# Tile phases three tiles earlier, from tables that count half a batch: a two-layer-norm block with a mixture of experts

## The chip, the cores and the metric

The kernel runs on one core of a Trainium2 chip. The metric is the device time of one execution in microseconds (us). The core's engines are called PE (matrix multiplication), DVE (vector), ACT (scalar), POOL (GpSimd) and SP (which here only issues transfers); they run side by side, each in its own program order, and wait for one another through semaphores.

## What is computed

The input x is 8 batches of 512 tokens of 128 values. Two blocks follow each other, each added to x after a layer norm. The first is a linear recurrence over the tokens of a batch between two linear layers. The second sends each token to two of eight experts:

```python
x = x + _layernorm(_L0_attn_ref(_layernorm(x), W_in, b_in, W_out, b_out, decay, mix))
x = x + _layernorm(_L0_ffn_ref(_layernorm(x), gate_kernel, w0, w1, wo))

# _L0_attn_ref, for one batch
inp = mix * x + (1.0 - mix) * shifted          # shifted: the token before
h = relu(inp @ W_in.T + b_in)
state = state * decay + h_t                    # a scan over the 512 tokens
out = states @ W_out.T + b_out

# _L0_ffn_ref, for one token and each of its two experts e (top 2 of x @ gate_kernel)
y = (silu(x @ w0[e]) * (x @ w1[e])) @ wo[e]    # 128 -> 512 -> 128
out = sum of y * softmax weight over the two experts
```

## The kernel before

**Two kinds of work.** Batch work is done for a batch of 512 tokens: first norm, mixing, scan, second norm, third norm, gate, choice of two experts, and the place of each of the 1024 (token, expert) pairs in a table in memory, `expert_rows`, that has a region for each expert. Tile work is done for a tile of 128 rows of one expert's region. There are 71 tiles (`TILES`): 64 full ones and up to 7 that are partly filled. PE's part of a tile is a transposition (`turn_tile`, L1512), two layers of three 512-wide matmuls each (`two_layers`, L1517 to L1519), four transpositions (`turn_gated`, L1552) and the last layer (`last_layer`, L1568).

**Rows and results.** POOL sends a batch's rows to `expert_rows` with 8 indirect transfers, two for each quarter of the batch (`send_row(b, n)`, L411); n runs from 0 to 7. SP loads a tile's 128 rows from there (`load_tile`, L311 to L315) into a ring of 16. POOL also sends each tile's result to `pair_rows` (`send_y(t)`, L422); at the end SP loads these back per group of batches (`load_pairs`) for the last norm.

**Phases.** Which expert a tile belongs to isn't known ahead, so the tiles are given out in 7 phases (`PHASES`). When batch p has been counted (`count_i`, L905), DVE makes the table of phase p (`full_tiles` to `use_tiles`, L927 to L988) from the full tiles that batches 0 to p hold; phase p has the tiles 8(p-1) to 8p-1, the last phase all tiles from 48 on, the partly filled among them. Before the loads of a phase SP waits for its table and for all row sends of the batches up to p (L325 to L327), and in the last phase for the padding rows too.

**Order.** All engines follow one order that is written out by hand. A head does batches 0 to 2 whole and parts of batches 3 to 7. The main loop then has a slot for each tile t, in which PE runs `turn_tile(t)`, `two_layers(t-1)`, `turn_gated(t-2)` and `last_layer(t-3)`, ACT takes the result of tile t-4 (`take_y`, L607), and POOL sends it. Each slot also has one step s = t mod 8 of a round k = t // 8 of batch work (`a_slot`, in two or three parts per engine): the round's steps take batch k+4 through the scan, batch k+3 through the gate, and send the rows of batch k+2. POOL sends two rows in each of the steps 0 to 3. In round 0 of the loop batch 3 goes `times_w_out` (L1449, L1453), `sums2` (L817), the power on POOL (L399, L402), `residual` (L826), and batch 4 follows it in the same PSUM bank with `turn1` (L1434). The last norm (`sum_pairs` to `add_normed`) runs in the slots from 62 on and behind the loop, shared by DVE, ACT (`normalise4`, L621) and POOL (`one_over_sd`, `add_normed`).

## Time and profile before

| | |
|---|---|
| Runs | 311.62, 311.77, 311.84 us; median 311.77 |
| The profiled execution | 311.71 us; span from the first to the last instruction 309.9 us |
| PE busy | 251.9 us, 81% of the span |
| DVE, ACT, POOL busy | 206.7 us (67%), 181.9 us (59%), 175.7 us (57%) |
| Chain that ended last | PE 74%, DVE 9%, POOL 5%, DMA 5%, the rest 3% or less each |
| TensorE clock granted, mean | 0.900 of full speed |

The shares are means over three unlike stretches: a head of some 62 us in which the batches go one after another through all engines, the loop of 71 slots, and a tail of some 20 us behind the last matmul. What bounds each is read from the instructions in order of time in that stretch.

### The profile page before, as it was taken

Reading aid. Unit: us, or ns where it says so; the run is one execution under the profiler, and the core shown is the slowest. Engines: PE = TensorE matmul, PEld = TensorE weight load, DVE = VectorE, ACT = ScalarE, POOL = GpSimd, SP = SyncE. Lnnn points to the kernel's source line nnn. Section 1 sums busy time; section 2 is a strip of 40 time slices with the busy share of each in tenths; the row PEclk is TensorE's granted clock in tenths of the full one; section 3 lists DMA queues with packets and bytes.
Section 4 is the critical chain, followed back from the end, with each engine's and each line's share of the span. In section 5 each row is a group of like instructions: output and inputs, shape, how many; then the busy total and the mean of one; then the engine's idle time right before and its main releaser. Section 6 shows DMA issues by size and latency. Waiting matters only on the chain.

```text
span 309.9 us, 6818 instructions
## 1 busy us (share of the span) xinstructions
PE 251.9 (81%) x1615; PEld 214.6 (69%) x1615; DVE 206.7 (67%) x926; ACT 181.9 (59%) x439; POOL 175.7 (57%) x197
## 2 busy tenths in 40 slices
PE   0574444369999999999999999999999999999300
PEld 0241442257889888898889888888888888898300
DVE  3779799756587659549656946785653444889672
ACT  3575464416676865757674676566566666678501
POOL 7028377357327865874775687777333333558821
PEclk9996555567999999999999999999999999999855
DMA  5999511131121122113212211432332119020056
GB/s 154 187 381 305 142 53 54 43 79 44 40 67 45 44 63 77 46 53 86 65 44 73 68 45 59 105 110 86 81 85 68 51 35 412 29 79 15 0 152 186
DMA packets 27971, 29.56 MB, mean 95 GB/s; under 512 B 4538, under 2 KB 21148, under 8 KB 27936
## 3 DMA queue, kind: packets, MB, share of 16 engines
q1 hardware_dynamic: 22672, 20.04, 22.9%
q0 software_dynamic: 4544, 8.97, 9.0%
q8 instruction: 16, 0.26, 0.4%
q10 hardware_dynamic: 720, 0.13, 0.3%
q14 instruction: 19, 0.16, 0.2%
HBM read 17.53 MB, written 12.05 MB: 95 GB/s over the span
## 4 chain that ended last, share of the span: by engine, by line
PE 74%; DVE 9%; POOL 5%; DMA 5%; issue 3%; ACT 3%; POOLq 0%; SPq 0%; DVEq 0%; ACTq 0%
PE bank L1568 20%; PE bank L1519 11%; PE bank L1517 11%; PE bank L1518 11%; PE bank L1552 10%; POOL expert_rows L411 3%; PE bank L1512 3%; PE bank L1442 2%; PE bank L1469 2%; PE bank L1453 2%; DMA sb_early<-pair_rows 1%; DMA sb_x<-in_L_attn_x 1%; DVE sb_early L811 1%; PE bank L1462 1%; PE bank L1434 1%
## 5 line engine op out<-in xcount | busy, mean ns | idle before, releaser
L422 POOL DMA_INDIRECT pair_rows<-sb_y_rows,sb_y_pair x71 | 71.0, 1000 | 57.4 <-ACT sb_y_rows L607 38.3
L411 POOL DMA_INDIRECT expert_rows<-sb_row,sb_place x64 | 63.7, 995 | 30.8 <-issue 17.6
L1568 PE MATMUL bank<-sb_w_raw,sb_gatedT 128*128 x568 | 75.1, 275 | 0.3 <-ACT sb_gatedT L597 0.3
L1220 DVE TENSOR_TENSOR sb_w_raw<-bank,sb_w_raw 128x512 f32<-128x512 f32 x71 | 49.0, 690 | 33.7 <-PE bank L1519 23.4
L1568 PEld LDWEIGHTS bank<-sb_w_raw,sb_gatedT 128*128 128x128 f32 x568 | 69.0, 192 | 0.4 <-issue 0.4
L597 ACT ACTIVATE sb_gatedT<-bank 128x512 f32<-128x512 f32 x71 | 42.3, 596 | 35.3 <-PE bank L1552 35.1
L1517 PE MATMUL bank<-sb_w_parts,sb_x_hi 128*128 x142 | 62.9, 443 | 0.0
L1518 PE MATMUL bank<-sb_w_parts,sb_x_lo 128*128 x142 | 56.8, 400 | 0.0
L1519 PE MATMUL bank<-sb_w_parts,sb_x_hi 128*128 x142 | 56.8, 400 | 0.0
L592 ACT ACTIVATE sb_w_raw<-bank 128x512 f32<-128x512 f32 x71 | 42.6, 600 | 7.5 <-PE bank L1519 6.5
L1213 DVE TENSOR_TENSOR sb_x_lo<-bank,sb_x_hi 128x128 fp32r<-128x128 f32 x71 | 20.4, 287 | 36.5 <-ACT sb_x_hi L587 35.9
L1552 PE MATMUL bank<-sb_ident,sb_w_raw 128*128 128x128 f32 x284 | 43.3, 275 | 0.4 <-DVE sb_w_raw L1220 0.4
L587 ACT ACTIVATE sb_x_hi<-bank 128x128 fp32r<-128x128 f32 x71 | 19.7, 277 | 38.2 <-PE bank L1512 38.1
L1552 PEld LDWEIGHTS bank<-sb_ident,sb_w_raw 128*128 128x128 f32 x284 | 35.1, 141 | 9.2 <-DVE sb_w_raw L1220 0.5
L1519 PEld LDWEIGHTS bank<-sb_w_parts,sb_x_hi 128*128 128x128 f32 x142 | 27.2, 192 | 6.5
L1517 PEld LDWEIGHTS bank<-sb_w_parts,sb_x_hi 128*128 128x128 f32 x142 | 27.5, 194 | 4.8 <-issue 1.6
L1518 PEld LDWEIGHTS bank<-sb_w_parts,sb_x_lo 128*128 128x128 f32 x142 | 27.4, 193 | 3.2
L607 ACT ACTIVATE sb_y_rows<-bank,sb_y_weight 128x128 f32<-128x128 f32 x71 | 25.6, 363 | 0.0
L1512 PE MATMUL bank<-sb_ident,sb_taken_rows 128*128 128x128 f32 x71 | 20.0, 282 | 4.1 <-DMA sb_taken_rows<-expert_rows 4.1
L1442 PE MATMUL bank<-sb_early,sb_w_inT 128*128 128x512 f32 x16 | 12.2, 855 | 9.2 <-DVE sb_early L803 9.2
L261 POOL TENSOR_TENSOR sb_w_parts<-sb_w_raw,sb_w_parts 128x512 fp32r<-128x512 f32 x8 | 9.9, 1266 | 15.6 <-ACT sb_w_parts L554 15.6
L541 ACT ACTIVATE sb_row<-sb_x,sb_nm,sb_rs 128x128 f32<-128x128 f32 x32 | 14.3, 487 | 7.4 <-DVE sb_nm L766 7.4
(177 smaller groups left out, 348.9 us busy)
## 6 DMA issues: line engine op xcount, KB each, us to landing
sb_taken_rows<-expert_rows SPq DMA_DIRECT2D x71, 65.5 KB, 1.9
sb_w_raw<-in_L_ffn_w SPq DMA_DIRECT2D x2, 2048.0 KB, 14.8
sb_w_raw<-pair_rows SPq DMA_DIRECT2D x3, 1024.0 KB, 7.2
out_dram<-sb_x SPq DMA_DIRECT2D x3, 512.0 KB, 6.2
pair_rows<-sb_y_rows,sb_y_pair POOLq DMA_INDIRECT x71, 2.3
sb_x<-in_L_attn_x SPq DMA_DIRECT2D x4, 256.0 KB, 6.0
expert_rows<-sb_row,sb_place POOLq DMA_INDIRECT x64, 2.5
sb_early<-pair_rows SPq DMA_DIRECT2D x2, 512.0 KB, 3.9
```

What stands on the lines that cost most here:

```text
L411: pool.indirect_dma_start(expert_rows[:, :], bass.IndirectOffsetOnAxis(ap=place[b % ROWS][:, k, j:j + 1], axis=0), row[b % ROWS][:, j, :], ...
L422: pool.indirect_dma_start(pair_rows[:, :], bass.IndirectOffsetOnAxis(ap=y_pair[group % 2][:, t % PAIRS:t % PAIRS + 1], axis=0), y_rows[slo ...
L592: act.activation(silu[t % 2][:], p_l1[:], ACT.Silu).then_inc(c["silu"], 1)
L597: act.activation(gatedT[t % 2][:], p_gatedT[:], ACT.Copy).then_inc(c["gatedT"], 1)
L607: act.activation(y_rows[t % Y_SLOTS][:], p_y[t % 2][:, 0:D], ACT.Copy, scale=y_weight[group % 2][:, t % PAIRS:t % PAIRS + 1]).then_inc(c[" ...
L1220: dve.tensor_tensor(gated[t % 2][:], p_l2[:], silu[t % 2][:], ALU.mult).then_inc(c["gated"], 1)
L1512: pe.transpose(p_xeT[:, 0:P], taken_rows[:, t % RING, 0:D], ident[:]).then_inc(c["xeT_ps"], 1)
L1517: pe.matmul(to, x_hi, w_hi, start=True, stop=False)
L1518: pe.matmul(to, x_lo, w_hi, start=False, stop=False)
L1519: return pe.matmul(to, x_hi, w_lo, start=False, stop=True)
L1552: last = pe.transpose(p_gatedT[:, n * P:(n + 1) * P], gated[t % 2][:, n * P:(n + 1) * P], ident[:])
L1568: last = pe.matmul(p_y[t % 2][:, 0:D], gatedT[t % 2][:, n * P:(n + 1) * P], wo.rearrange("p o d -> p (o d)"), start=(n == 0), stop=(n == F ...
```

## The change

The phases begin three tiles earlier (`SHIFT = 3`): at tiles 0, 5, 13, 21, 29, 37 and 45. The table of phase p counts batches 0 to p-1 and the first half of batch p; PE makes that count with three more matmuls per batch in `ranks`. There is a semaphore for each half of a batch's rows, and SP waits for the first half of batch p alone, except in the last phase, which waits for both halves of all batches. A slot's step is now (t+3) mod 8; the first three slots do two steps of round 0 each. POOL sends one row in each of the eight steps. `put(2)` and `ranks(2)` move from the loop into the head, whose order is rewritten on DVE, ACT and PE. In the last norm the groups are smaller (batch 6 has its own), ACT normalises batches 0 to 6 instead of 0 to 3, and DVE adds batches 2 to 6.

The core of the diff (`...` marks what is left out):

```diff
+SHIFT = 3
-FULL_TILES = STEP * (PHASES - 1)
+FULL_TILES = STEP * (PHASES - 1) - SHIFT
...
-        s_sent = [sem(f"rows_sent{n}") for n in range(ROWS)]
+        s_sent = [[sem(f"rows_sent{n}_{half}") for half in range(2)] for n in range(ROWS)]
...
+        def first_tile(p):
+            return max(STEP * (p - 1) - SHIFT, 0)
...
             for t in range(TILES + 5):
-                yield t // STEP, t % STEP, t
+                yield (t + SHIFT) // STEP, (t + SHIFT) % STEP, t
...
+        def parts_of(k, s, t, part, of):
+            if t < SHIFT:
+                return [(0, 2 * t + part, n) for n in range(of)] if part < 2 else []
+            return [(k, s, part)]
...
                 for b in range(max(0, p - ROWS + 1), p + 1):
-                    sp.wait_ge(s_sent[b % ROWS], sent_by(b))
+                    sp.wait_ge(s_sent[b % ROWS][0], sent_by(b))
+                    if b < p or p == PHASES:
+                        sp.wait_ge(s_sent[b % ROWS][1], sent_by(b))
...
                 b1, b2, sent = k + 4, k + 3, k + 2
-                if s < G:
-                    send_row(sent, K * s)
-                    send_row(sent, K * s + 1)
+                send_row(sent, s)
...
                 if t == FIRST_OLD_TILES + 9:
                     one_over_sd(0, *SD_GROUPS[0])
+                elif t == FIRST_OLD_TILES + 11:
+                    one_over_sd(1, *SD_GROUPS[1])
                 elif t == FIRST_OLD_TILES + 12:
-                    one_over_sd(1, *SD_GROUPS[1])
+                    add_normed(0)
                 elif t == FIRST_OLD_TILES + 13:
-                    add_normed(0)
+                    one_over_sd(2, *SD_GROUPS[2])
                 elif t == FIRST_OLD_TILES + 14:
                     add_normed(1)
-                elif t == FIRST_OLD_TILES + 15:
-                    one_over_sd(2, *SD_GROUPS[2])
                 elif t == FIRST_OLD_TILES + 16:
-                    add_normed(2)
-
-            add_normed(3)
-            one_over_sd(3, *SD_GROUPS[3])
+                    one_over_sd(3, *SD_GROUPS[3])
+
+            one_over_sd(4, *SD_GROUPS[4])
...
+                elif t == FIRST_OLD_TILES + 17:
+                    normalise4(3, 6, 0, G)
...
+                at = G if b == B - 1 else G + 1
+                dve.tensor_scalar(count_i[n][:], p_second(b)[:, at * E:(at + 1) * E],
...
-            split_rest(4, 6)
-            scan(3)
-            split_rest(6, 8)
-            rest_offset()
+            rest_sums(10, 16)
+            rest_mean_var()
+            mix_rows(3)
+            split_rest(0, 2)
             top(2)
             choose(2)
+            split_rest(2, 4)
+            put(2)
+            split_rest(4, 8)
+            scan(3)
+            rest_offset()
...
+                if b < B - 1:
+                    for j in (0, 1, G):
+                        pe.matmul(p_rank[:, (G + 1) * E:(G + 2) * E], ones_b[:],
+                                  taken[n][:, j, :], start=(j == 0), stop=(j == G))
```

How the instructions stand now, at three places.

PE at the first slots. L1434 (L1459 in the changed kernel) is `turn1(4)`, the transposition of batch 4; L1512 (L1540) a tile's transposition; L1517 to L1519 (L1545 to L1547) a tile's layers. Before, the end of slot 1 and the start of slot 2:

```order
L1517 MATMUL bank<-sb_w_parts,sb_x_hi 128x512
L1518 MATMUL bank<-sb_w_parts,sb_x_lo 128x512
L1519 ISA
L1519 MATMUL bank<-sb_w_parts,sb_x_hi 128x512
L1527 TENSOR_LOAD sb_tile_chunk_i
L1527 ISA x2
L1434 MATMUL bank<-sb_ident,sb_early 128x128 x4
L1512 MATMUL bank<-sb_ident,sb_taken_rows 128x128
```

And in the changed kernel slot 0 and the start of slot 1:

```order
L1540 MATMUL bank<-sb_ident,sb_taken_rows 128x128
L1474 MATMUL bank<-sb_b_parts,sb_ones_b 128x512
L1478 MATMUL bank<-sb_w_outT,sb_early 128x128 x4
L1556 TENSOR_LOAD sb_tile_chunk_i
L1556 ISA x2
L1459 MATMUL bank<-sb_ident,sb_early 128x128 x4
L1540 MATMUL bank<-sb_ident,sb_taken_rows 128x128
L1545 ISA
L1545 MATMUL bank<-sb_w_parts,sb_x_hi 128x512
```

Batch 4's transposition stood behind the layers of tile 0; it now stands ahead of them, and ahead of tile 1's transposition.

POOL at the rows of batch 7, the last ones. `expert_rows` is a row send (L411, now L428), `pair_rows` the send of a tile's result (L422, now L439). Before:

```order
L411 DMA expert_rows<-sb_row,sb_place 34688x131 x2
L422 DMA pair_rows<-sb_y_rows,sb_y_pair 8192x128
L411 DMA expert_rows<-sb_row,sb_place 34688x131 x2
L422 DMA pair_rows<-sb_y_rows,sb_y_pair 8192x128
L411 DMA expert_rows<-sb_row,sb_place 34688x131 x2
L422 DMA pair_rows<-sb_y_rows,sb_y_pair 8192x128
L411 DMA expert_rows<-sb_row,sb_place 34688x131 x2
L422 DMA pair_rows<-sb_y_rows,sb_y_pair 8192x128 x23
```

In the changed kernel the last five of the eight rows, which go with the slots 40 to 44:

```order
L428 DMA expert_rows<-sb_row,sb_place 34688x131
L439 DMA pair_rows<-sb_y_rows,sb_y_pair 8192x128
L428 DMA expert_rows<-sb_row,sb_place 34688x131
L439 DMA pair_rows<-sb_y_rows,sb_y_pair 8192x128
L428 DMA expert_rows<-sb_row,sb_place 34688x131
L439 DMA pair_rows<-sb_y_rows,sb_y_pair 8192x128
L428 DMA expert_rows<-sb_row,sb_place 34688x131
L439 DMA pair_rows<-sb_y_rows,sb_y_pair 8192x128
L428 DMA expert_rows<-sb_row,sb_place 34688x131
L439 DMA pair_rows<-sb_y_rows,sb_y_pair 8192x128 x22
```

The last row went with slot 43, five slots ahead of the last phase's first tile (48); it now goes with slot 44, one slot ahead of that tile (45).

ACT behind the last slots. L625 (L641) is `normalise4`, L607 (L623) the result of a tile, L597 (L613) the copy ahead of a tile's last layer. Before:

```order
L625 ACTIVATE sb_w_raw<-sb_w_raw,sb_nm,sb_rs 128x128 x4
L607 ACTIVATE sb_y_rows<-bank,sb_y_weight 128x128
L597 ACTIVATE sb_gatedT<-bank 128x512
L625 ACTIVATE sb_w_raw<-sb_w_raw,sb_nm,sb_rs 128x128 x4
L607 ACTIVATE sb_y_rows<-bank,sb_y_weight 128x128 x2
L633 ACTIVATE sb_early<-sb_early,sb_nm,sb_rs 128x128 x2
```

And in the changed kernel:

```order
L641 ACTIVATE sb_w_raw<-sb_w_raw,sb_nm,sb_rs 128x128 x4
L623 ACTIVATE sb_y_rows<-bank,sb_y_weight 128x128
L613 ACTIVATE sb_gatedT<-bank 128x512
L623 ACTIVATE sb_y_rows<-bank,sb_y_weight 128x128
L641 ACTIVATE sb_early<-sb_early,sb_nm,sb_rs 128x128 x4
L623 ACTIVATE sb_y_rows<-bank,sb_y_weight 128x128
L649 ACTIVATE sb_early<-sb_early,sb_nm,sb_rs 128x128 x2
```

The results of tiles 69 and 70 were taken one after the other; the normalisation of batch 6 (`sb_early`) now stands between them.

## Rows read from the trace of the kernel before

**Rows 1.** Windows of the loop: stretch, length, busy time per engine, clock, DMA share, GB/s

```profile
103.00:130.00 27.00, 27.00 (x190) 23.64 (x190) 18.23 (x89) 18.70 (x48) 18.84 (x21) 1.00 0.21 61
```

**Rows 2.** PE in order of time: start, length, line; transpositions of tiles 6, 67 and 68

```profile
85.58 0.31 PE L1512 MATMUL bank<-sb_ident,sb_taken_rows 128*128 128x128 f32 x1
...
272.25 0.27 PE L1512 MATMUL bank<-sb_ident,sb_taken_rows 128*128 128x128 f32 x1
...
275.08 0.27 PE L1512 MATMUL bank<-sb_ident,sb_taken_rows 128*128 128x128 f32 x1
```

**Rows 3.** The chain that ended last, at tile 0: start, length, what

```profile
56.92 2.39 DMA expert_rows<-sb_row,sb_place
...
60.40 1.85 DMA sb_taken_rows<-expert_rows
```

**Rows 4.** DVE in order of time at the end of the head

```profile
55.78 1.23 DVE L811 TENSOR_TENSOR_SCAN sb_early<-sb_decay_row,sb_early 128x512 f32<-128x512 f32 x1
56.92 1.32 DVE L261 TENSOR_TENSOR sb_w_parts<-sb_w_raw,sb_w_parts 128x512 fp32r<-128x512 f32 x2
...
58.56 0.39 DVE L858 MAX8 sb_top<-bank 128x8 f32<-128x8 f32 x4
...
63.12 0.29 DVE L1213 TENSOR_TENSOR sb_x_lo<-bank,sb_x_hi 128x128 fp32r<-128x128 f32 x1 [2.41 <-ACT sb_x_hi L587]
63.33 0.18 DVE L892 TENSOR_TENSOR sb_rank_f<-bank,sb_region_f 128x32 f32<-128x32 f32 x1
...
64.01 0.16 DVE L929 TENSOR_SCALAR sb_tiles_i<-sb_count_i 128x8 int32<-128x8 int32 x1
```

**Rows 5.** PE in order of time at the first slots

```profile
62.66 0.22 PE L1482 MATMUL bank<-sb_taken,sb_ones_b 128*128 128x24 bf16 x3
...
62.77 0.59 PE L1449 MATMUL bank<-sb_b_parts,sb_ones_b 96*128 96x512 bf16 x1
...
64.93 0.78 PE L1517 MATMUL bank<-sb_w_parts,sb_x_hi 128*128 x1
...
67.17 0.40 PE L1519 MATMUL bank<-sb_w_parts,sb_x_hi 128*128 x1
69.81 0.63 PE L1434 MATMUL bank<-sb_ident,sb_early 128*128 128x128 f32 x4 [2.24 <-DVE sb_x L826]
```

**Rows 6.** The chain inside one tile late in the loop

```profile
271.08 0.44 PE bank L1552 x4
271.52 0.89 PE bank L1568 x8
```

**Rows 7.** DVE and POOL in order of time, beside each other in the head

```profile
22.57 1.17 DVE L766 SCALAR_TENSOR_TENSOR sb_nm<-sb_mv,sb_rs 128x4 f32<-128x4 f32 x1
...
21.20 7.41 POOL L261 TENSOR_TENSOR sb_w_parts<-sb_w_raw,sb_w_parts 128x512 fp32r<-128x512 f32 x6 [14.10 <-ACT sb_w_parts L554]
```

**Rows 8.** ACT and POOL in order of time: a result taken and sent, and a busy POOL

```profile
272.73 0.36 ACT L607 ACTIVATE sb_y_rows<-bank,sb_y_weight 128x128 f32<-128x128 f32 x1
...
273.95 0.98 POOL L422 DMA_INDIRECT pair_rows<-sb_y_rows,sb_y_pair  x1 [1.28 <-ACT sb_y_rows L607]
...
211.72 1.00 POOL L422 DMA_INDIRECT pair_rows<-sb_y_rows,sb_y_pair  x1 [0.30 <-issue]
```

**Rows 9.** Windows on PE around 70 us: stretch, length, PE busy, granted clock, DMA share, GB/s

```profile
67.60:69.80 2.20, 0.00 (x0) 1.00 0.43 102
...
70.80:73.50 2.70, 2.70 (x9) 0.50 0.09 28
```

**Rows 10.** ACT and POOL in order of time in the tail

```profile
287.66 0.35 ACT L607 ACTIVATE sb_y_rows<-bank,sb_y_weight 128x128 f32<-128x128 f32 x1
...
288.38 1.64 ACT L625 ACTIVATE sb_w_raw<-sb_w_raw,sb_nm,sb_rs 128x128 f32<-128x128 f32 x4
...
294.69 0.97 POOL L422 DMA_INDIRECT pair_rows<-sb_y_rows,sb_y_pair  x1 [0.30 <-issue]
...
303.29 1.04 POOL L447 TENSOR_TENSOR sb_rs<-sb_sd,sb_minus_half 128x4 f32<-128x4 f32 x1
```

More of the change, by code:

```diff
@@ L466, in _ @@
             for k, s, t in slots():
-                a_slot(k, s)
+                for step in steps_of(k, s, t):
+                    a_slot(*step)
                 send_y(t - 4)
@@ L536, in normalise3 @@
                     if b >= ROWS:
-                        act.wait_ge(s_sent[b % ROWS], sent_by(b - ROWS))
+                        for half in range(2):
+                            act.wait_ge(s_sent[b % ROWS][half], sent_by(b - ROWS))
                     act.activation(to[:, :, D], token2_f[:, b * G:(b + 1) * G], ACT.Copy)
@@ L980, in use_tiles @@
             def use_tiles(p):
-                done["clipped"] = signal(dve.tensor_scalar(clipped[:], ends[:], float(STEP * P),
+                taken_now = float(len(tiles_of_phase(p)) * P)
+                done["clipped"] = signal(dve.tensor_scalar(clipped[:], ends[:], taken_now,
                                                            None, ALU.min))
@@ L1315, in _ @@
             start2(0)
-            scan(1)
             residual(0)
             start3(0)
+            scan(1)
+            offset3(0)
+            mix_rows(2)
             start2(1)
-            mix_rows(2)
-            offset3(0)
             residual(1)
-            start3(1)
-            rest_sums(0, 8)
             top(0)
             choose(0)
+            sums3(1)
+            put(0)
+            mean_var(3, 1, mv3, stats3)
+            scan(2)
             offset3(1)
-            put(0)
-            scan(2)
             start1(3)
-            rest_sums(8, 16)
-            rest_mean_var()
+            rest_sums(0, 4)
             start2(2)
+            rest_sums(4, 10)
+            residual(2)
             top(1)
             choose(1)
+            sums3(2)
+            put(1)
+            mean_var(3, 2, mv3, stats3)
             offset1(3)
-            put(1)
-            split_rest(0, 1)
-            residual(2)
-            split_rest(1, 3)
-            start3(2)
-            mix_rows(3)
-            split_rest(3, 4)
             offset3(2)
@@ L1361, in _ @@
                 if k in ROUNDS:
-                    a_slot(k, s, 0)
+                    for part in parts_of(k, s, t, 0, 2):
+                        a_slot(*part)
                 times_gate_curve(t - 1)
@@ L1365, in _ @@
                 if k in ROUNDS:
-                    a_slot(k, s, 1)
+                    for part in parts_of(k, s, t, 1, 2):
+                        a_slot(*part)
                 if FULL_TILES - 5 <= t < FULL_TILES - 5 + B:
@@ L1415, in _ @@
             aggregate(7)
-            offset(3)
-            normalise4(3, 7, G // 2, G)
-            dve.wait_ge(d["normed_here"], 4)
+            offset(4)
+            normalise4(4, 7, G // 2, G)
+            dve.wait_ge(d["normed_here"], 1)
             add_last(G // 2)
@@ L1492, in a_slot @@
                     if k == 0 and s == 0:
-                        ranks(2)
                         times_w_out(3)
@@ L1524, in chunk_of @@
                 if is_tile(t):
-                    if t == 0 or t % STEP == 0 and t <= FULL_TILES:
-                        pe.wait_ge(s_table, t // STEP + 1)
+                    for p in range(1, PHASES + 1):
+                        if t == first_tile(p):
+                            pe.wait_ge(s_table, p)
                     chunks[t] = pe.value_load(tile_chunk_i[0:1, t:t + 1], min_val=0,
@@ L1580, in _ @@
             times_w_out(1)
-            times_w_in(2)
             turn2(0)
             times_gate(0)
+            times_w_in(2)
             ranks(0)
+            times_w_out(2)
             turn2(1)
-            times_w_out(2)
             times_gate(1)
             ranks(1)
+            turn2(2)
             turn1(3)
+            times_gate(2)
             times_w_in(3)
-            turn2(2)
-            times_gate(2)
+            ranks(2)
             for k, s, t in slots():
@@ L1599, in _ @@
                 two_layers(t - 1)
-                a_slot(k, s, 0)
+                for part in parts_of(k, s, t, 0, 2):
+                    a_slot(*part)
                 chunk_of(t)
@@ L1603, in _ @@
                 last_layer(t - 3)
-                a_slot(k, s, 1)
+                for part in parts_of(k, s, t, 1, 2):
+                    a_slot(*part)
 _INS = ["L0_attn_x", "L0_attn_W_in", "L0_attn_b_in", "L0_attn_W_out", "L0_attn_b_out",
```

126 lines of the change are left out of this document (65 added, 61 removed).

## The prediction

> **What bounds the kernel now.** I read the windows of the loop first, to see whether any engine but PE can set its pace. In a stretch of 27.00 us PE is busy for 27.00, at the full clock of 2.4 GHz, while DVE, ACT and POOL are busy for 18 to 19 [rows 1]; the other windows between 76 and 286 us look the same. From one tile's transposition to the next it is 275.08 - 272.25 = 2.83 us [rows 2], batch work comes on top. So nothing that frees another engine inside the loop can gain. The time can move in four ways: through the head (when PE gets into this state), through PE work that is added, through a new wait that stops PE, and through the tail behind the last tile.
>
> Then the chain of waits at tile 0. The last row send of batch 1 starts at 56.92 and lands 2.39 later; the load of tile 0 goes out at 60.40 and lands after 1.85, at 62.25 [rows 3]. From the start of a phase's last row send to its first tile's rows it is thus 62.25 - 56.92 = 5.33 us. The reader should keep this number.
>
> Then DVE and PE in order of time. DVE works through the head almost without a break, down to 60.7 (a wait of 2.41 ends at 63.12) [rows 4]. PE, behind tile 0's layers, waits 2.24 us for `residual(3)` before batch 4's transposition at 69.81 [rows 5]. After that it waits no more; tile 6 is transposed at 85.58 [rows 2].
>
> Last the tail: tile 70's result is sent at 294.69 [rows 10], and everything behind it (load, sums, norm, write-out) is one chain.
>
> **The head.** The point to compare is a tile's transposition behind step 5 of round 0: tile 6 at 85.58 before, tile 3 now. Three tiles less are done by then, so the change breaks even if tile 3 comes at 85.58 - 3 x 2.83 = 77.09.
>
> The earlier half-batch wait saves 4 of 16 sends of 1.30 each [rows 8], some 5 us of row arrival, but rows are not what ends the wait: tile 0's upper part on ACT stands behind `normalise1(4)`, which waits for `rest_offset`, now DVE's last step of the head. What counts is `scan(3)` just ahead of that. Before, it starts at 55.78 [rows 4]. The changed list has the same steps ahead of it and three more: `top(2)` and `choose(2)`, from 58.56 to 60.71 = 2.15; `put(2)`, from 63.33 to 64.01 = 0.68; two halves of `split_rest`, 1.32 less their overlap, 1.25 [rows 4]. That is 4.08, so with unchanged waits `scan(3)` starts at 59.86 and ends 1.23 later, at 61.1. PE's `times_w_out(3)`, which stood behind tile 0's transposition at 62.77 [rows 5], can start there. From it to batch 4's transposition it is 69.81 - 62.77 = 7.04 of dependent work through PE, DVE, POOL and DVE again; so that comes at 68.1, or 1.7 earlier.
>
> But the order on PE shows that tile 0's layers, which ran inside this chain from 64.93 to 67.57 [rows 5], now stand behind it. From batch 4's transposition to tile 6's PE worked 85.58 - 69.81 = 15.77 without a break. To tile 3 it has to do the same less two whole tiles (2 x 2.83) and one tile's four transpositions and last layer (0.44 + 0.89) [rows 6]: 15.77 - 6.99 = 8.8. I add 0.7 (an estimate) for one wait: batch 3's transposition needs `normalise3(3)`, and two steps in one slot leave ACT no slot to hide it in. 68.1 + 8.8 + 0.7 = 77.6, so the head costs **+0.5**. Bounds: DVE's waits in the new order may be 1.5 us shorter or longer in sum, which gives -1.0 to +2.0.
>
> Here a rule bears on it. One DVE instruction on four elements takes 1.17 us at 22.57, and it ends at 23.7, when POOL's second subtraction ends (21.20 + 2 x 7.41 / 6) [rows 7]. In the new order `scan(1)` and `offset3(0)` stand beside these subtractions. The Trainium skill (SBUF — State Buffer, section Who interferes with whom) says that a VectorE instruction with two SBUF inputs and a GpSimd instruction that reads SBUF share a read port, and that one blocks the other for its whole length. The row agrees. By that rule alone the head would be later by up to one subtraction, 1.2 us, for `scan(1)`.
>
> **PE work added.** Three small matmuls in `ranks` for batches 3 to 6 in the loop. Three such take 0.22 us together at half clock [rows 5]; I take 0.1 per batch, **+0.4** (0.2 to 0.9).
>
> **The last phase's wait.** This is the large term. Phase 7 begins at tile 45 and waits for both halves of batch 7. Row n = 7 is sent in step 7 of round 5, which is slot 44: 44 + 3 = 5 x 8 + 7. In POOL's order it stands behind the result of tile 39, which POOL sends in slot 43. A result is taken by ACT at 272.73 to 273.09 in a slot that began at 272.25, and sent from 273.95 to 274.93 [rows 2, 8]: 1.70 into its slot, for 0.98. The row send follows 0.30 later [rows 8], at 1.70 + 0.98 + 0.30 = 2.98 into slot 43, which is 0.15 into slot 44 (round 5 has no batch work on PE, so slots are 2.83). Rows reach tile 45 5.33 later [rows 3], at 5.48 into slot 44. PE wants them at 2.83. It stops for 5.48 - 2.83 = **2.7 us**, and everything behind stops with it: PE runs in order, and tile 45's transposition opens the slot. Before, row 7 went with slot 43 for tile 48. Bounds: if POOL finds tile 39's result ready and starts it as soon as ACT is done, 0.84 into the slot, and row and load land half a microsecond sooner, 1.3; under the load of other transfers, 3.3. Earlier phases wait only for row 3 of their batch, five slots ahead, and for a table three tiles ahead, as before: nothing.
>
> **The clock.** The one pause of this size, 2.2 us with PE idle, was followed by 1.2 GHz for 2.7 us, from 70.8 to 73.5 [rows 9]; PE was busy all that time, so it lost half of it. A pause of 2.7 in the loop should cost the same: **+1.35** (0 if the clock holds).
>
> **The tail.** POOL's queue is shorter (fewer additions, a power of 4 instead of 12 columns). But in ACT's order tile 70's result now stands behind batch 6's normalisation, which waits for a power on POOL, which stands behind the send of tile 68. Tile 68's result is ready at 287.66 + 0.35 = 288.01 [rows 10]; sent 0.86 later for 0.98 [rows 8]: 289.85; the power of four columns, 1.04, with its addition 1.3: 291.15; the offset on DVE 0.2; the normalisation 1.64, tile 70's result 0.35 [rows 10], its send 0.86 later: 294.2, against 294.69. But ACT now has four normalisations (1.64) in each of six slots beside some 1.5 of tile work, which is more than 2.83, and DVE waits for POOL's powers one slot earlier; if that makes tile 68's result 0.9 late, the send is at 295.1. From -0.5 to +0.4, with PE's own waits there up to +1.3; I take **0.0**. The chain behind the send is unchanged.
>
> **The sum.** +0.5 + 0.4 + 2.7 + 1.35 + 0.0 = +4.95, on the profiled execution's 311.71 (span 309.9 and 1.81 around it): 316.7 us. The median of the runs, 311.77, is 0.06 higher, which I leave aside.
>
> **Rivals.**
> - The clock holds through the pause, as it did through the pause itself at 67.6 to 69.8 [rows 9]; the low level came after it. Then 311.71 + 3.6 = 315.3. For it: the pause comes in a loop that is busier than the head. Chance 0.23.
> - DVE is held by POOL as at 22.57 [rows 7]: in the head `scan(1)` waits for one subtraction, 7.41 / 6 = 1.2 us, and in the tail DVE's additions wait for POOL's powers in the same way (taken as half of that, 0.6): 316.7 + 1.8 = 318.5. Against it: of DVE's many instructions beside these subtractions few took longer than usual. Chance 0.10.
> - The other side: faster. The place is tile 0, the mechanism that its rows are what the head waits for: 62.25 was their landing, and 4 sends of 1.30 less bring them 5.2 us earlier. If DVE's new list has so few waits that `rest_offset` and `scan(3)` are through when the rows land (57 instead of 61), the head gives up to -5.2: 311.71 - 5.2 + 0.4 + 2.7 = 309.6 with the clock held, 311.0 with it lost. It decides from a head gain of some 4.5. Against it: the 4.08 us of steps added ahead of `scan(3)`. Chance 0.10.
> - No change to speak of: the pause at its low end (1.3), the clock held, the head at -1.0, the tail at -0.5, matmuls 0.4: 311.9. The phases begin earlier, but everything around cancels. Chance 0.09.
>
> **How the numbers follow.** The forecast has the remaining 0.48. Faster and slower mean by more than 0.2% (0.62 us), about what a measurement of this kernel can tell from no change. Faster is the third rival, 0.10; same is the fourth, 0.09; the forecast and the first two rivals are slower, 0.81. The forecast alone spans 315.2 to 318.2 (head and pause at their bounds against each other). For 8 in 10 the range goes down to the no-change case, 311.6, leaving out the faster one, and up to the port case with a longer pause, 319.5: about 0.16 outside.
>
> **What the changed profile would show.** The head: batch 4's transposition at about 68, tile 3's at about 77.6; if tile 3 comes before 76, my account of DVE's list is wrong. The pause: PE waits once for a load, about 2.7 us, at tile 45's transposition, with the last row send some 2.7 us ahead of it; if there is no wait on PE there, the forecast fails. The clock: a window of 0.50 just behind that pause. The tail: tile 70's send 14 to 16 us before the end of the span as now, and on ACT a wait for the offset between the results of tiles 69 and 70.

## The result, and the profile after

The changed kernel takes 322.71 us (median of 10 runs, 321.12 to 323.95), the kernel before 311.69 us beside it (10 runs, 310.78 to 312.54): a ratio of 1.0348, 95% interval 1.0319 to 1.0377. The forecast was 316.7 us, with a range up to 319.5. The direction was right, the size was less than half of what came: +11.0 us for +4.95.

The profiled execution took 321.01 us with a span of 319.1, against 311.71 and 309.9 before. So the profile shows 9.2 of the 11.0 us; where the rest is, the first experiments tell. Its page says that PE is as busy as before, 253.2 for 251.9 us, so nearly all that was added is waiting:

```profile
PE 253.2 (79%) x1636; PEld 214.9 (67%) x1636; DVE 203.2 (64%) x917; ACT 187.1 (59%) x451; POOL 178.6 (56%) x197
```

I read PE's list in order of time at the places of the prediction. First the head (batch 4's transposition is L1459, a tile's L1540); it answers to [rows 5] and, for tile 3, to [rows 2]:

```profile
62.37 0.61 PE L1474 MATMUL bank<-sb_b_parts,sb_ones_b 96*128 96x512 bf16 x1 [4.71 <-DVE sb_early L832]
...
69.40 1.09 PE L1459 MATMUL bank<-sb_ident,sb_early 128*128 128x128 f32 x4 [4.72 <-DVE sb_x L847]
...
76.24 0.65 PE L1487 MATMUL bank<-sb_ident,sb_row 128*128 128x128 f32 x4 [0.99 <-ACT sb_row L557]
...
79.40 0.30 PE L1540 MATMUL bank<-sb_ident,sb_taken_rows 128*128 128x128 f32 x1
```

Batch 4's transposition comes at 69.40 (forecast 68.1), tile 3 at 79.40 (77.6). The point at which the shift pays was 77.09: the head costs 2.3 us. Then tiles 44, 45, 46 and 70:

```profile
211.39 0.27 PE L1540 MATMUL bank<-sb_ident,sb_taken_rows 128*128 128x128 f32 x1
...
217.31 0.30 PE L1540 MATMUL bank<-sb_ident,sb_taken_rows 128*128 128x128 f32 x1 [2.91 <-DMA sb_taken_rows<-expert_rows]
...
220.24 0.27 PE L1540 MATMUL bank<-sb_ident,sb_taken_rows 128*128 128x128 f32 x1
...
289.30 0.27 PE L1540 MATMUL bank<-sb_ident,sb_taken_rows 128*128 128x128 f32 x1
```

And the same tiles 44, 46 and 70 in the kernel before:

```profile
207.01 0.27 PE L1512 MATMUL bank<-sb_ident,sb_taken_rows 128*128 128x128 f32 x1
...
212.68 0.27 PE L1512 MATMUL bank<-sb_ident,sb_taken_rows 128*128 128x128 f32 x1
...
280.76 0.27 PE L1512 MATMUL bank<-sb_ident,sb_taken_rows 128*128 128x128 f32 x1
```

Differences of these starts give a ledger of the 9.2 us:

| Stretch | Worked out | us | Forecast (bounds) |
|---|---|---|---|
| Head, to tile 3 | 79.40 - 77.09 | 2.3 | 0.5 (-1.0 to 2.0) |
| Batch rounds, to tile 44 | 211.39 - 207.01 - 2.3 | 2.1 | 0.4 (0.2 to 0.9) |
| Last phase's wait, to tile 46 | 220.24 - 212.68 - 4.4 | 3.2 | 2.7 (1.3 to 3.3) |
| Clock behind it | granted at 1.00 here | 0 | 1.35 |
| Tail: to tile 70, and from its send to the end | (289.30 - 280.76 - 7.6) + (15.9 - 15.2) | 1.6 | 0.0 (-0.5 to 1.3) |

The wait is where it was forecast: row 7 of batch 7 is sent at 211.57, 0.18 into slot 44 (forecast 0.15), and lands with the load at 217.2; PE stops for 2.91. POOL:

```profile
211.57 1.43 POOL L428 DMA_INDIRECT expert_rows<-sb_row,sb_place  x1 [0.30 <-DVE sb_y_pair L1257]
```

The surprise is the second line. There are no waits for a load in it. The five slots in which PE computes the ranks are longer than in the kernel before, by 0.36 to 0.39 us in the rounds 0, 2, 3 and 4 and by 0.83 in round 1, 2.3 together; slot 33 is 0.24 shorter. In slot 12 (round 1) of the changed kernel, PE:

```profile
110.52 0.40 PE L1547 MATMUL bank<-sb_w_parts,sb_x_hi 128*128 x1
110.76 0.18 PE L1501 MATMUL bank<-sb_taken,sb_ones_b 128*128 128x8 bf16 x1
110.80 0.22 PE L1505 MATMUL bank<-sb_taken,sb_ones_b 128*128 128x8 bf16 x3
...
110.98 0.18 PE L1514 MATMUL bank<-sb_taken,sb_ones_b 128*128 128x32 bf16 x1
111.77 0.41 PE L1582 MATMUL bank<-sb_ident,sb_w_raw 128*128 128x128 f32 x2 [0.61 <-issue]
```

The ranks themselves (L1501 to L1514) start without delay behind the layers and take some 0.3 us. Behind them PE stands for 0.61 us and waits for nothing that the profile shows. DVE, at the same time:

```profile
109.21 0.16 DVE L1253 TENSOR_TENSOR sb_not_first<-sb_taken_rows,sb_tile_expert 128x4 f32<-128x4 f32 x1
...
109.73 0.17 DVE L1267 TENSOR_SCALAR sb_y_weight<-sb_signed 128x4 f32<-128x4 f32 x1
...
110.48 0.23 DVE L906 TENSOR_REDUCE sb_taken<-sb_taken 128x8 bf16<-128x40 bf16 x1
```

What the ranks read (L906) is finished at 110.71, 0.05 us ahead of their start (0.3 us in the other rounds); four small instructions for the results of tiles 8 to 11 (L1253 to L1267) stand ahead of it, inside the choice of the experts. In the kernel before, in slot 15, it is finished at 115.87 for a start at 116.55, and PE goes on at once. DVE and PE there:

```profile
115.65 0.22 DVE L885 TENSOR_REDUCE sb_taken<-sb_taken 128x8 bf16<-128x40 bf16 x1
```

```profile
116.55 0.18 PE L1476 MATMUL bank<-sb_taken,sb_ones_b 128*128 128x8 bf16 x1
...
116.69 0.18 PE L1485 MATMUL bank<-sb_taken,sb_ones_b 128*128 128x32 bf16 x1
116.72 0.31 PE L1552 MATMUL bank<-sb_ident,sb_w_raw 128*128 128x128 f32 x1
```

These four instructions go with every fourth tile (t mod 4 = 3), the choice with step 6. Before, step 6 was t mod 8 = 6 and never met them; shifted by three it is t mod 8 = 3 and always does.

### The profile page after: what moved, and what is told of

It is laid out like the page before. It is cut to its first block, busy times and chain, and to the rows that moved or that the text cites. A ratio compares the mean times of both kernels' runs of the same rounds, so it can differ in the third digit from the quotient of the medians.

```text
span 319.1 us, 6876 instructions
## 1 busy us (share of the span) xinstructions
PE 253.2 (79%) x1636; PEld 214.9 (67%) x1636; DVE 203.2 (64%) x917; ACT 187.1 (59%) x451; POOL 178.6 (56%) x197
## 4 chain that ended last, share of the span: by engine, by line
PE 66%; DVE 13%; ACT 7%; DMA 5%; issue 4%; POOL 3%; POOLq 0%; SPq 0%; DVEq 0%; ACTq 0%
PE bank L1598 17%; PE bank L1545 10%; PE bank L1547 10%; PE bank L1546 9%; PE bank L1582 9%; PE bank L1540 2%; ACT sb_early L530 2%; PE bank L1494 2%; PE bank L1478 2%; DVE sb_early L832 2%; ACT sb_row L557 2%; PE bank L1459 1%; PE bank L1467 1%; DVE sb_w_parts L264 1%; DMA sb_early<-pair_rows 1%
## 5 line engine op out<-in xcount | busy, mean ns | idle before, releaser
L439 POOL DMA_INDIRECT pair_rows<-sb_y_rows,sb_y_pair x71 | 73.2, 1031 | 65.1 <-ACT sb_y_rows L623 45.5
L428 POOL DMA_INDIRECT expert_rows<-sb_row,sb_place x64 | 64.6, 1010 | 25.6 <-issue 17.2
L1545 PE MATMUL bank<-sb_w_parts,sb_x_hi 128*128 x142 | 62.5, 440 | 0.3 <-DVE sb_x_lo L1234 0.3
L613 ACT ACTIVATE sb_gatedT<-bank 128x512 f32<-128x512 f32 x71 | 42.5, 598 | 33.5 <-PE bank L1582 32.5
L1547 PE MATMUL bank<-sb_w_parts,sb_x_hi 128*128 x142 | 56.4, 397 | 0.0
L1546 PE MATMUL bank<-sb_w_parts,sb_x_lo 128*128 x142 | 56.0, 395 | 0.0
L1582 PEld LDWEIGHTS bank<-sb_ident,sb_w_raw 128*128 128x128 f32 x284 | 34.4, 140 | 11.7 <-issue 3.0
L1547 PEld LDWEIGHTS bank<-sb_w_parts,sb_x_hi 128*128 128x128 f32 x142 | 26.8, 189 | 6.4
L1545 PEld LDWEIGHTS bank<-sb_w_parts,sb_x_hi 128*128 128x128 f32 x142 | 27.2, 192 | 5.0 <-issue 1.6
L623 ACT ACTIVATE sb_y_rows<-bank,sb_y_weight 128x128 f32<-128x128 f32 x71 | 25.7, 362 | 0.7 <-DVE sb_y_weight L1267 0.4
L1540 PE MATMUL bank<-sb_ident,sb_taken_rows 128*128 128x128 f32 x71 | 19.9, 281 | 3.6 <-DMA sb_taken_rows<-expert_rows 2.9
L264 POOL TENSOR_TENSOR sb_w_parts<-sb_w_raw,sb_w_parts 128x512 fp32r<-128x512 f32 x8 | 10.8, 1379 | 14.7 <-ACT sb_w_parts L570 14.7
L1540 PEld LDWEIGHTS bank<-sb_ident,sb_taken_rows 128*128 128x128 f32 x71 | 10.7, 151 | 4.9 <-issue 4.0
```

The costliest lines, as they stand in the source:

```text
L428: pool.indirect_dma_start(expert_rows[:, :], bass.IndirectOffsetOnAxis(ap=place[b % ROWS][:, k, j:j + 1], axis=0), row[b % ROWS][:, j, :], ...
L439: pool.indirect_dma_start(pair_rows[:, :], bass.IndirectOffsetOnAxis(ap=y_pair[group % 2][:, t % PAIRS:t % PAIRS + 1], axis=0), y_rows[slo ...
L613: act.activation(gatedT[t % 2][:], p_gatedT[:], ACT.Copy).then_inc(c["gatedT"], 1)
L623: act.activation(y_rows[t % Y_SLOTS][:], p_y[t % 2][:, 0:D], ACT.Copy, scale=y_weight[group % 2][:, t % PAIRS:t % PAIRS + 1]).then_inc(c[" ...
L1540: pe.transpose(p_xeT[:, 0:P], taken_rows[:, t % RING, 0:D], ident[:]).then_inc(c["xeT_ps"], 1)
L1545: pe.matmul(to, x_hi, w_hi, start=True, stop=False)
```

## The experiments

My theory was now four separate causes, one for each line of the ledger. Four kernels, each with one edit to the changed kernel, tell it from one common cause.

**Rows by two.** Batch 7 alone sends two rows per slot again:

```diff
-                send_row(sent, s)
+                if sent < B - 1:
+                    send_row(sent, s)
+                elif s < G:
+                    send_row(sent, K * s)
+                    send_row(sent, K * s + 1)
```

> The changed kernel, but batch 7's eight rows go two per slot in the first four slots of round 5, as all rows did before; the other batches keep one row per slot. My theory, from the changed kernel's trace: PE's stop of 2.91 us at tile 45 comes from the place of the last row send (211.57) and from nothing else. Then the last row goes four slots earlier, PE doesn't stop at tile 45, its transposition comes 3.1 us earlier relative to tile 44 (2.83 after it instead of 5.92), and the whole is 3.1 us shorter (some 319.6 for 322.7). Rival: POOL has three sends of 1.3 us in four slots of 2.83 us, falls behind with the results, and the loads of the last phase wait for something else too (table, padding rows); then a stop of at least 1 us remains, or PE stops elsewhere. Second rival, on the spread of the times (321.1 to 324.0): the slower ones lose the full clock behind the pause, and without a pause the spread shrinks to that of the kernel before (310.8 to 312.5).

Measured: 318.15 us (4 runs, 318.12 to 318.21), ratio 1.0205 (1.0188 to 1.0222). Tile 45 comes 2.86 behind tile 44 (211.56, 214.42), without a wait:

```profile
214.42 0.27 PE L1544 MATMUL bank<-sb_ident,sb_taken_rows 128*128 128x128 f32 x1
```

It was 5.92 behind, so that is 3.1 us at this place, but 4.56 of the median, and the spread of the times went from 2.8 us to 0.1. So the second rival holds as well, at least in part: of the ten timed executions of the changed kernel four stand at 321.1 to 321.2, near the profiled one, and six at 322.5 to 324.0. The profiled one kept the full clock behind the stop; in the next three experiments, which have the stop too, the profiled execution lost it and took 1.4 to 1.6 us more from tile 45 to 46. I put the other 1.5 us of the median down to this. The slowest executions lie 2.8 us up, more than one such loss; what they met no trace shows. The 0.1 was luck: the later kernels without the stop spread by 0.3 to 1.8 us, the kernel before by 1.8. The windows on PE behind tile 45 (stretch, length, PE busy, granted clock, DMA share, GB/s) show the clock; in the changed kernel:

```profile
217.40:219.00 1.60, 1.60 (x8) 1.00 0.33 82
219.00:221.00 2.00, 2.00 (x17) 1.00 0.28 73
```

and in the third experiment, whose tile 45 is at 217.39:

```profile
217.40:219.00 1.60, 1.60 (x6) 0.82 0.33 79
219.00:221.00 2.00, 2.00 (x10) 0.50 0.28 76
```

**Weights behind the choice.** In the slots of step 6 the four instructions go behind it:

```diff
-                pairs_of_tiles(t)
+                if s != 6:
+                    pairs_of_tiles(t)
                 if k in ROUNDS:
                     for part in parts_of(k, s, t, 1, 2):
                         a_slot(*part)
+                if s == 6:
+                    pairs_of_tiles(t)
```

> The changed kernel, but in the slots of step 6 DVE makes the weights of the results (four small instructions, 0.60 us together) behind the choice of the experts instead of ahead of it. My theory: PE loses 0.36 us per round (0.84 in round 1) at the ranks, in round 4 too, which has no added matmuls, because these four instructions now stand ahead of the choice, so that the choice is ready only at the moment at which PE wants it. Then tile 44, which is 4.38 us behind its time in the kernel before, is some 1.7 us nearer, and the whole is 1.7 us shorter (321.0 for 322.7). Rival: the three added matmuls cost the 0.36 themselves; then nothing changes (within 0.3 us), and round 4's loss has another cause.

Measured: 320.37 us (4 runs, 319.57 to 320.50), 1.0267 (1.0249 to 1.0285). Tile 44 comes at 209.17, 2.2 us earlier; 0.24 of it was there at tile 3 already, 2.0 are the rounds, of the ledger's 2.1. In slot 12 the choice is finished at 109.52 for a start at 110.14, and the wait behind the ranks is gone, though the three added matmuls (L1508) are there:

```profile
110.14 0.18 PE L1504 MATMUL bank<-sb_taken,sb_ones_b 128*128 128x8 bf16 x1
110.18 0.22 PE L1508 MATMUL bank<-sb_taken,sb_ones_b 128*128 128x8 bf16 x3
...
110.35 0.18 PE L1517 MATMUL bank<-sb_taken,sb_ones_b 128*128 128x32 bf16 x1
110.39 0.63 PE L1585 MATMUL bank<-sb_ident,sb_w_raw 128*128 128x128 f32 x4
```

So the rival falls: the added matmuls cost 0.07 to 0.11 us per batch. This line belongs to an order on DVE.

**The last norm of before**, all of it: groups, normalisations, additions and powers in their former slots. The core:

```diff
-SD_GROUPS = ((0, 2), (2, 4), (4, 6), (6, 7), (7, 8))
+SD_GROUPS = ((0, 2), (2, 4), (4, 7), (7, 8))
...
-                elif t == FIRST_OLD_TILES + 17:
-                    normalise4(3, 6, 0, G)
...
-                    add_normed(5)
+                    normalise4(2, 5, 0, G)
```

> The changed kernel with the last norm as it was before (groups, powers, additions and normalisations in the slots of before). My theory: the new last norm costs 1.0 us of PE stops at tiles 69 and 70 (DVE waits for POOL's powers, and one DVE instruction takes 1.67 us beside a POOL addition) and 0.67 us behind the last result's send. Then tile 70's transposition comes 7.5 instead of 8.5 us later than in the kernel before, from its send to the end it is 15.2 instead of 15.9 us, and the whole is 1.7 us shorter (321.0). Rival: the late results are due to the shift and not to the norm; then tile 70 stays 8.5 us behind, and the whole changes by less than 0.5 us.

Measured: 320.76 us (4 runs, 319.90 to 323.22), 1.0296 (1.0240 to 1.0352). PE's stops are gone: tile 70 is as far behind the kernel before (9.17) as tile 68 (9.18).

```profile
289.93 0.27 PE L1539 MATMUL bank<-sb_ident,sb_taken_rows 128*128 128x128 f32 x1
```

The profiled execution lost the clock behind the stop (above), hence 9.2 and not 7.6. From the last send to the end it is 319.6 - 303.85 = 15.75 us, not 15.2, so half a microsecond there isn't the norm's. The traces show where it is. The last piece of the result is written out 3.9 us ahead of the end in the kernel before (305.99), 4.5 in the changed kernel (314.61) and here (315.14), and lands 2.3 later in all three. Behind that no engine is busy: what is longer is the closing of the program, 2.2 for 1.6 us, and so it is in every kernel with the shift. What lengthens it stays open.

**Tile 0's layers first.** PE computes them where it waits for batch 3's residual:

```diff
-                two_layers(t - 1)
+                if t != 1:
+                    two_layers(t - 1)
...
                 chunk_of(t)
+                if t == 0:
+                    pe.wait_ge(c["x_lo"], 1)
+                    two_layers(0)
```

> The changed kernel, but PE computes the two layers of tile 0 ahead of batch 4's transposition, where they stood before, and not behind it and behind tile 1's transposition. My theory: PE stands still for 4.7 us there (64.7 to 69.4) while tile 0's input is ready at 64.8, and the layers cost 2.4 us at 1.2 GHz behind it. Then batch 4's transposition stays at 69.4, tile 3's comes at 77.2 instead of 79.4, and the whole is 2.2 us shorter (320.5). Rival: what ends at tile 3 is the chain of batch 3's second norm (DVE, POOL, DVE, ACT) to its transposition at 76.24; then tile 3 moves by less than 1 us.

Measured: 322.82 us (4 runs, 320.09 to 323.36), 1.0335 (1.0281 to 1.0389): nothing. Tile 3 comes at 79.49. The layers did move, to 64.73; but what took their place behind batch 4's transposition is a wait for the mixed rows of batch 4, and at 1.2 GHz the work that follows:

```profile
66.92 0.40 PE L1547 MATMUL bank<-sb_w_parts,sb_x_hi 128*128 x1
69.16 0.63 PE L1459 MATMUL bank<-sb_ident,sb_early 128*128 128x128 f32 x4 [1.85 <-DVE sb_x L847]
69.63 0.27 PE L1540 MATMUL bank<-sb_ident,sb_taken_rows 128*128 128x128 f32 x1
71.73 2.07 PE L1467 MATMUL bank<-sb_early,sb_w_inT 128*128 128x512 f32 x2 [1.83 <-DVE sb_early L824]
```

The windows on PE behind it, in the same kernel:

```profile
71.70:73.60 1.90, 1.87 (x3) 0.50 0.00 0
73.60:76.40 2.80, 2.80 (x9) 0.50 0.20 64
```

In the changed kernel the second of these windows stands at 1.00. So this kernel doesn't tell the chain from the clock: the last of batch 3's normalised rows, which PE waits for at 76.24 in the changed kernel, are ready 0.9 us earlier on ACT, at 75.29, but PE, busy at 1.2 GHz from 73.60 without a break, comes to them at 76.38:

```profile
74.80 0.49 ACT L557 ACTIVATE sb_row<-sb_x,sb_nm,sb_rs 128x128 f32<-128x128 f32 x1
```

My reading was that the end of the head is a chain from scan(3) to the gate over all engines, which tiles only fill. The traces of the two kernels bear it out: from batch 3's output layer to the tile behind the gate it was 85.58 - 62.77 = 22.81 us with PE waiting 2.24 of them, and is 79.40 - 62.37 = 17.03 with waits of 4.72 and 0.99. Three tiles less, worth 8.5 us of PE, shorten it by 5.8. The scan's own experiment, below, tests it. The next four kernels keep the rows by two, so that no stop scatters their times.

**The three edits together** (rows, weights, norm).

> The three edits of the first runs together on the changed kernel: batch 7's rows two per slot, the results' weights behind the choice, the last norm of before. If they are three separate causes, their gains add up: 4.56 us of medians for the rows (stop and clock), 2.0 to 2.2 for the weights, 1.0 for the norm, so 322.7 - 7.7 = 315.0 us, and what is left against the kernel before (311.8) is the head, tile 3 at 79.4 instead of 77.09, and some half microsecond at the end. Rival: they share a cause (each lets PE run ahead, and the next wait takes it up); then the sum is 1 us or more short of that, 316 or more.

Measured: 314.80 us (4 runs, 314.73 to 315.25), 1.0101 (1.0077 to 1.0124). They add up: 318.15 - 314.80 = 3.35 for weights and norm, of which 2.4 are there at tile 44 (209.16 for 211.56), so the norm is worth 1.0.

**The scan first.** On DVE, batch 3's scan ahead of six of the weight subtractions:

```diff
             choose(2)
-            split_rest(2, 4)
-            put(2)
-            split_rest(4, 8)
             scan(3)
             rest_offset()
+            put(2)
+            split_rest(2, 4)
...
                     sums2(b2)
                     mean_var(2, b2, mv2, stats2)
+                    split_rest(4, 8)
```

> The changed kernel with batch 7's rows two per slot (318.15 us, spread 0.1), and in the head DVE scans batch 3 and computes the offset of batches 4 to 7 right behind the choice of batch 2; the four subtractions that stood ahead of the scan go behind the second norm's sums of batch 3, where DVE waits 1.4 us for POOL. My theory: what ends the head is the chain scan(3), output layer, second norm, batch 4's transposition, third norm, gate, which is some 17 us long whatever tiles stand in it; the scan comes 4.3 us earlier (56.8 for 61.1), the subtractions give back 1.1, so batch 4's transposition comes at 66.4 and tile 3's at 76.4 (for 69.4 and 79.4), and the whole at 315.2. Rival: PE's clock. It is at 1.2 GHz up to 71.7 in the changed kernel and comes back only behind PE work; with the chain earlier PE waits as often, and the work behind is done at 1.2 GHz; then tile 3 comes at 77.5 to 78.5 and the whole at 316.3 to 317.3. Second rival: ACT (the first norm of batch 4, and two steps per slot) holds the chain; then tile 3 moves by less than 1 us.

Measured: 314.70 us (4 runs, 314.24 to 315.24), 1.0099 (1.0074 to 1.0123), 3.45 less than with the rows alone. The scan starts at 56.33 (60.91 with the rows alone), batch 4's transposition at 65.73 (69.22), tile 3 at 75.77 (79.57). DVE and PE:

```profile
56.33 1.21 DVE L836 TENSOR_TENSOR_SCAN sb_early<-sb_decay_row,sb_early 128x512 f32<-128x512 f32 x1
```

```profile
65.73 1.09 PE L1463 MATMUL bank<-sb_ident,sb_early 128*128 128x128 f32 x4 [5.82 <-DVE sb_x L851]
...
75.77 0.30 PE L1544 MATMUL bank<-sb_ident,sb_taken_rows 128*128 128x128 f32 x1
```

Of the 4.6 us by which the scan is earlier, 3.8 arrive at tile 3. The clock is back by 69.1, so the rivals fall, and the chain is shown to start at the scan.

**All four edits.**

> The changed kernel with all four edits: rows of batch 7 two per slot, weights behind the choice, last norm of before, scan of batch 3 first. My theory: the gains add up, 315.0 for the first three and 3.0 less for the scan: 312.0, against 311.8 of the kernel before. Tile 3 at 76.4 is 0.7 ahead of the point at which the three tiles' shift pays (77.09), so from there on this kernel would be ahead of the one before by 0.7, and lose half a microsecond at its end. Rival: the head's gain is lost to the clock; 313 to 314.

Measured: 312.04 us (10 runs, 311.85 to 312.68), 1.0000 (0.9989 to 1.0011). Tile 44 comes at 207.01, as in the kernel before; that it does so to the hundredth is luck. The profiled execution (312.68) was the slowest of the ten. Beside POOL's subtractions in its head an offset on DVE took 1.18 us and a cast in the choice 1.30 (0.27 and 0.16 in the kernel of the scan's experiment, where another instruction took 0.99 for 0.20), and the scan started at 57.17, 0.84 later; tile 3 came at 76.93. The four edits take the whole loss back. Three of them undo a part of the change. The scan's does more than that: it gives 3.8 us at tile 3, where the head had lost 2.3, and so makes up for the half microsecond at the end, which none of the four removes.

**POOL's addition later.** Rows by two, and POOL adds batch 1 behind the last send:

```diff
-                elif t == FIRST_OLD_TILES + 14:
-                    add_normed(1)
...
+            add_normed(1)
             one_over_sd(4, *SD_GROUPS[4])
```

> The changed kernel with batch 7's rows two per slot (318.15 us), and POOL adds batch 1's normalised result behind the last result's send and not in slot 70. My theory: the one DVE instruction of 1.67 us on 128x3 elements in the last norm (0.15 to 0.2 elsewhere) is held by this POOL addition, which runs beside it, and PE's stop of 1.05 us at the transpositions of tile 70's hidden values is its consequence. Then that instruction takes 0.2 us, this stop goes to 0.3 or less, and the whole is 0.7 to 1.0 us shorter. Rival: the instruction waits for the send of an older result; then it stays long, and so does the stop.

Measured: 317.99 us (4 runs, 317.77 to 318.11), 1.0196 (1.0173 to 1.0219). The mechanism holds, the price doesn't. In the changed kernel this DVE instruction and POOL's addition, in order of time, run beside each other:

```profile
292.94 1.67 DVE L1253 TENSOR_TENSOR sb_not_first<-sb_taken_rows,sb_tile_expert 128x3 f32<-128x3 f32 x1
```

```profile
293.28 1.29 POOL L469 TENSOR_TENSOR sb_x<-sb_x,sb_w_raw 128x512 f32<-128x512 f32 x1
```

and on DVE of this experiment:

```profile
290.07 0.15 DVE L1256 TENSOR_TENSOR sb_not_first<-sb_taken_rows,sb_tile_expert 128x3 f32<-128x3 f32 x1
```

PE's stop of 1.05 goes too (one of 0.72, for ACT, comes ahead of the last layer), but the whole gains 0.16, too little to be told from nothing: the two intervals overlap, and the kernel before is 0.4 apart in the two series. Tile 70's result on ACT waits behind batch 6's normalisation, and that for a power on POOL behind tile 68's send. Tile 68's result comes no earlier for it: ACT takes it at 293.86 here, at 293.75 with the rows alone. ACT of this experiment:

```profile
297.61 1.65 ACT L644 ACTIVATE sb_early<-sb_early,sb_nm,sb_rs 128x128 f32<-128x128 f32 x4 [2.67 <-DVE sb_nm L1293]
299.17 0.35 ACT L626 ACTIVATE sb_y_rows<-bank,sb_y_weight 128x128 f32<-128x128 f32 x1
```

**Two versions beyond.** All four edits, and the third norm of batch 3 earlier on DVE and ACT (its core below); then also the first layer of tile 0 where PE waits, in the manner of the fourth experiment.

```diff
+                if t == 1:
+                    a_slot(0, 3, 0)
                 times_gate_curve(t - 1)
...
-                        normalise3(b2, 0, 1)
+                        normalise3(b2, 0, 1 if k else G)
```

> All four edits (312.04 us), and in the head's last chain batch 3's third norm goes earlier: its offset on DVE ahead of the product for tile 0, its four normalisations on ACT in one slot and not in two. My theory: with the scan moved, batch 3's second transposition on PE (73.78) is what the end of the head waits for, and its input is held by two orders, the offset behind a product that waits for PE (1.0 us idle on DVE), and the last normalisation behind tile 2's upper part; then tile 3 comes some 1 us earlier than 76.9 and the whole at 311.0, faster than the kernel before (311.8 to 312.2) by 0.3%. Rival: PE itself is late, as it computes tile 0's and 1's layers at 1.2 GHz up to 72; then less than 0.4 us.

> As the one with the earlier norm, and PE computes the first layer of tile 0 ahead of batch 4's transposition, where it waits 5.8 us. My theory: three matmuls at 1.2 GHz (1.3 us) leave the stretch behind it, and now that the norm's chain is shorter, PE is what ends the head; tile 3 comes 1 us earlier again, the whole at 310.0. Rival: as with both layers moved, the waits of PE become longer behind it and the clock comes back later; then no gain, or a loss of up to 0.5 us.

Measured: 310.98 us (12 runs, 310.45 to 312.25), 0.9977 (0.9962 to 0.9991), and 310.83 us (12 runs, 309.83 to 311.30), 0.9966 (0.9952 to 0.9980). Both are faster than the changed kernel, and, by 0.2% and 0.3% with intervals that leave 1 out, than the one before; tile 3 comes at 75.89 and 75.60. Between the two nothing can be told: the gain of the second was 0.15 us where 1.0 was expected, and its clock comes back no earlier.

## Why the prediction was wrong, point by point

**What bounds the kernel** was right: PE in the loop, DVE in the head. The last experiments gain only where a chain that PE waits for becomes shorter.

**The head (0.5, measured 2.3).** Mis-sized, beyond its upper bound of 2.0. From batch 3's output layer to batch 4's transposition it was 69.40 - 62.37 = 7.03, forecast 7.04; the scan was late, 61.09 for 59.86. Three DVE instructions of the changed head beside POOL's subtractions account for most of that: the scan of batch 1 took 1.65, an offset 0.97 and one in the choice 0.99, together 2.1 us above their usual 1.22, 0.15 and 0.15, against 1.0 for the one before [rows 7]. DVE in order of time:

```profile
22.21 1.65 DVE L832 TENSOR_TENSOR_SCAN sb_early<-sb_decay_row,sb_early 128x512 f32<-128x512 f32 x1
...
23.96 0.97 DVE L787 SCALAR_TENSOR_TENSOR sb_nm<-sb_mv,sb_rs 128x4 f32<-128x4 f32 x1
...
31.61 0.99 DVE L886 TENSOR_TENSOR sb_row<-sb_top 128x4 f32<-128x4 f32 x1
...
61.09 1.22 DVE L832 TENSOR_TENSOR_SCAN sb_early<-sb_decay_row,sb_early 128x512 f32<-128x512 f32 x1
```

and POOL:

```profile
21.50 5.87 POOL L264 TENSOR_TENSOR sb_w_parts<-sb_w_raw,sb_w_parts 128x512 fp32r<-128x512 f32 x4 [14.42 <-ACT sb_w_parts L570]
27.64 4.94 POOL L264 TENSOR_TENSOR sb_w_parts<-sb_w_raw,sb_w_parts 128x512 fp32r<-128x512 f32 x4 [0.27 <-ACT sb_w_parts L570]
```

No run takes POOL's subtractions away. But the holds differ between executions of the same head, and the scan follows: in the first experiment the scan of batch 1 took 1.19, 0.46 less, and batch 3's scan came 38.42 behind it instead of 38.88; with all four edits DVE was held longer than with the scan's alone, and batch 3's scan came 0.84 later (above). It is the rival in which DVE is held, at the 1.2 us it was given, in a case of its own; it belonged into the sum. The rule of the Trainium skill (SBUF — State Buffer, section Who interferes with whom) that I set beside it agrees with the trace: all three read two operands in SBUF, as does the instruction that went from 1.67 to 0.15 when POOL's addition was moved. The cast of 1.30 us above reads one, so the rule as I gave it doesn't cover every hold. The other 0.5 came behind batch 4's transposition, 79.40 - 69.40 = 10.0 for the forecast 9.5. There the error is one of view: I compared PE's work between two points and added 0.7 for one wait, while the stretch is a chain of batch work that PE only fills.

**PE work added (0.4, measured 2.1).** This step failed. I priced the three matmuls by their durations, and that was right (0.1 per batch, measured 0.07 to 0.11). What I left out is that a shift by three moves every step that goes by t mod 8 against everything that goes by t mod 4. The order of DVE at the choice would have shown it; I looked at PE, POOL and ACT.

**The last phase's wait (2.7, measured 3.2 with 2.91 of it a stop).** Right, place and mechanism, and the first experiment shows that it hangs on that row send alone.

**The clock (1.35).** Right in kind. It doesn't follow each time, though: the profiled execution kept 2.4 GHz, three others with a stop of 2.9 to 3.1 fell to 1.2 GHz for a while and took 1.4 to 1.6 us more from tile 45 to 46. In the median it is 4.56 - 3.06 = 1.5, if all of that is the clock; no trace was taken of a slower execution of the changed kernel itself.

**The tail (0.0, measured 1.6).** Wrong, and beyond its upper bound of 1.3. The order that I described, tile 70's result behind batch 6's normalisation behind a power, is what ends it, as the addition moved away shows, and its length was right: from tile 68's result at 297.07 to the last send 6.15 us, forecast 6.19. What I took at 0.0 is that this result itself comes late. PE waits for DVE ahead of tile 69, and DVE for one of POOL's powers; DVE, PE and POOL:

```profile
285.92 0.17 DVE L1290 SCALAR_TENSOR_TENSOR sb_nm<-sb_mv,sb_rs 128x8 f32<-128x8 f32 x1 [0.65 <-POOL sb_rs L462]
...
286.34 0.33 PE L1540 MATMUL bank<-sb_ident,sb_taken_rows 128*128 128x128 f32 x1 [0.70 <-DVE sb_x_lo L1234]
...
303.22 0.97 POOL L439 DMA_INDIRECT pair_rows<-sb_y_rows,sb_y_pair  x1 [1.28 <-ACT sb_y_rows L623]
```

So the norm costs 1.0, as the third experiment shows. The rest, 0.7, lies behind the last send, a chain that I called unchanged: 0.6 of it is the longer closing of the program.

**The range and the rivals.** Head, added PE work and tail all came out above their upper bounds. With every term at its upper bound the sum is 320.6 (2.0 + 0.9 + 3.3 + 1.35 + 1.3 on 311.71), so the bounds themselves, and not only the range up to 319.5, leave out 322.7. The 315.2 to 318.2 that I gave the forecast alone is the head at its bounds with the pause as it stands; the two against each other, as I wrote, give 315.8 to 316.8. The pair that the sum should have held together is pause with clock and DVE held by POOL; even with 1.8 added it gave 318.5. That the clock holds came true in the profiled execution, but not its 315.3. The faster one, rows as the bound of tile 0, is refuted by its own condition: tile 0 was transposed 5.1 us earlier, and its layers waited 13 us for the chain.

## What to carry to other kernels

When a schedule is shifted, list for every engine what goes by another period than the shift and see what it meets in the new slots; here an operand that was ready only just before it was wanted cost time though no wait shows. Before counting on earlier input, ask whether the stretch ahead of it is a chain of dependent work: then other work only fills it, and the start of the chain is what to move. A stop of PE is priced with the clock behind it, and several runs are needed to see it, as one profile can miss it.

## What the runs showed that I had not expected

The less lead an operand had on its matmul, the more PE lost in the instructions behind it, which waited for nothing: with 0.05 us of lead (round 1) the slot was 0.83 longer, with 0.3 (the other rounds) 0.36 to 0.39, and with 0.6 or more, in the second experiment, 0.07 to 0.11, which are the added matmuls. That PE's own issuing falls behind is my reading of the "issue" in the trace, not shown. And the clock behind a stop of 2.9 to 3.1 us held in one profiled execution and fell in three; the times of the changed kernel spread over 2.8 us, and what the clock doesn't explain of that is open. Last, the closing of the program behind the last write is 0.6 us longer in every kernel with the shift.
